# Softmax of two attentions: the row maximum subtracted by VectorE, or given to ScalarE's exponential as its bias

## The diff under test

The maximum is written negated (`negate=True`), and VectorE's subtraction is left out for all groups of both attentions. ScalarE computes the exponential directly from PSUM, one instruction for each head, with the negated maximum of the head as its per-partition bias. The factor 8^-0.5, which was the `scale` of the exponential, moves into the masks that the keys are multiplied with (`heads4s` in place of `heads4`), for the cross-attention of the second layer too. The other attentions keep their subtraction and one exponential for each group. The order in which the instructions are woven and the places of the filler products are new for all engines.

```diff
+SHIFTED = {"L1_attn": (0, 1, 2, 3), "L2_attn": (0, 1, 2, 3)}
+
+
+def HEADS_STEPS(block):
+    return merged(STEPS, dict(s_sub=QUARTERS - len(SHIFTED.get(block, ()))))
...
-TURNS = [[2, 2, 1, 2, 1, 2, 1, 1, 1, 1, 2, 2, 1, 6, 1, 1, 1, 1, 1, 1, 1, 1, 1, 1, 1, 1, 1, 5, 1, 1, 3, 2, 1, 2, 1, 1, 3, 2, 3,
...
+TURNS = [[0, 1, 1, 1, 3, 3, 1, 2, 3, 3, 1, 6, 1, 1, 4, 1, 1, 1, 1, 7, 4, 2, 1, 1, 1, 1, 1, 1, 2, 3, 4, 2, 2, 5, 2, 1, 1, 3, 1,
...
-HUMS = ['1000110001101001000111001111111110001110111111110111000101000111100111111100110000000111110000000000000000000000000000000001100010001111100000000000000000100010010000100000010101100000001010000000000000010011000010000',
...
+HUMS = ['0000001000010000000110111111110000000110111111111111000111000001100111011100010000101010000000000000000000000000000000000000001101011011111000000000000000001000000000000000001101100110001101000000000100001110010100000',
...
+                    elif t in c.shifted:
+                        act.wait_ge(*at("s_max", t + 1))
+                        for j in range(HQ):
+                            keys = slice(j * c.nk, (j + 1) * c.nk)
+                            ins = nc.scalar.activation(z.p[:, t, keys], z.bank[t][:, keys], of_table(ACT.Exp),
+                                                       bias=z.smx[:, t, j:j + 1])
+                            if j == HQ - 1:
+                                ins.then_inc(z.sem["p_ready"], 1)
+                            else:
+                                yield
                     else:
-                        act.wait_ge(*at("s_sub", t + 1))
+                        act.wait_ge(*at("s_sub", t + 1 - len([q for q in c.shifted if q < t])))
                         pv = z.p[:, t, 0:4 * c.nk]
-                        nc.scalar.activation(pv, pv, of_table(ACT.Exp), scale=c.scale).then_inc(z.sem["p_ready"], 1)
+                        nc.scalar.activation(pv, pv, of_table(ACT.Exp)).then_inc(z.sem["p_ready"], 1)
...
-                    nc.vector.tensor_reduce(z.smx[:, t, :], scores(t), AX.X, ALU.max).then_inc(z.sem["s_max"], 1)
+                    nc.vector.tensor_reduce(z.smx[:, t, :], scores(t), AX.X, ALU.max, negate=t in c.shifted).then_inc(z.sem["s_max"], 1)
                     yield
-                if t >= 1:
+                if t >= 1 and t - 1 not in c.shifted:
                     dve.wait_ge(*at("s_max", t))
                     nc.vector.tensor_tensor(z.p[:, t - 1, 0:4 * c.nk].rearrange("p (j k) -> p j k", j=4), scores(t - 1),
...
-                    nc.scalar.mul(z.kTx[:, j, :], z.kT, heads4[:, j:j + 1]).then_inc(z.sem["k_ready"], 1)
+                    nc.scalar.mul(z.kTx[:, j, :], z.kT, heads4s[:, j:j + 1]).then_inc(z.sem["k_ready"], 1)
...
-                    h4 = heads4s if pre == "L0x" else heads4
+                    h4 = heads4 if pre == "L2a" else heads4s
```

More of the change, by code:

```diff
@@ L130 @@
 LNT = merged(LN, dict(xnT_psum=1, xnT_ready=1))
-STEPS = dict(k_ready=1, v_ready=1, s_psum=4, s_max=4, s_sub=4, p_ready=4, pt_psum=4, pt_ready=4, o_psum=2, o_recip=1, o_ready=1)
+SHIFTED = {"L1_attn": (0, 1, 2, 3), "L2_attn": (0, 1, 2, 3)}
+def HEADS_STEPS(block):
+    return merged(STEPS, dict(s_sub=QUARTERS - len(SHIFTED.get(block, ()))))
+STEPS = dict(k_ready=1, v_ready=1, s_psum=4, s_max=4, p_ready=4, pt_psum=4, pt_ready=4, o_psum=2, o_recip=1, o_ready=1)
 CROSS = dict(k_ready=3, q_psum=1, q_ready=1, k_psum=1, v_psum=1)
@@ L147 @@
                                             y_psum=1, h_res=1, x_done=1)),
-    "L0_xattn": merged(dict(xs_ready=1), LNT, STEPS, END, CROSS, dict(s_mask=4)),
+    "L0_xattn": merged(dict(xs_ready=1), LNT, HEADS_STEPS("L0_xattn"), END, CROSS, dict(s_mask=4)),
     "L0_ffn": merged(LNT, dict(r_psum=1, r_step=7, y_psum=1, x_done=1)),
-    "L1_attn": merged(dict(xs_ready=1), LNT, STEPS, END, dict(k_ready=3, q_psum=1, q_ready=1, k_psum=1, v_psum=1, rope=5)),
-    "L1_xattn": merged(dict(xs_ready=1), LNT, STEPS, END, CROSS),
+    "L1_attn": merged(dict(xs_ready=1), LNT, HEADS_STEPS("L1_attn"), END, dict(k_ready=3, q_psum=1, q_ready=1, k_psum=1, v_psum=1, rope=5)),
+    "L1_xattn": merged(dict(xs_ready=1), LNT, HEADS_STEPS("L1_xattn"), END, CROSS),
     "L1_ffn": merged(times(LN, 4), dict(xnT_psum=4, xnT_ready=4, y_psum=6, h_res=2, xs_ready=1, x_done=1, c_psum=5, c_ready=5)),
-    "L2_attn": merged(dict(xs_ready=1), LNT, STEPS, END, dict(oT_ready=1, k_ready=4, smp_psum=2, smp_ready=2, q_psum=1, q_ready=1, smps_psum=4, smp_red=1, step_done=3,
+    "L2_attn": merged(dict(xs_ready=1), LNT, HEADS_STEPS("L2_attn"), END, dict(oT_ready=1, k_ready=4, smp_psum=2, smp_ready=2, q_psum=1, q_ready=1, smps_psum=4, smp_red=1, step_done=3,
                                             mT_psum=1, top=9, sel_psum=1, k_psum=1, v_psum=1,
@@ L187 @@
 V_BIAS = ["L0x", "L1a", "L1x", "L2a"]
-TURNS = [[2, 2, 1, 2, 1, 2, 1, 1, 1, 1, 2, 2, 1, 6, 1, 1, 1, 1, 1, 1, 1, 1, 1, 1, 1, 1, 1, 5, 1, 1, 3, 2, 1, 2, 1, 1, 3, 2, 3,
[19 rows of a table removed]
-HUMS = ['1000110001101001000111001111111110001110111111110111000101000111100111111100110000000111110000000000000000000000000000000001100010001111100000000000000000100010010000100000010101100000001010000000000000010011000010000',
-        '00001000000000001001000000110101100000001000001010001000011000000000001000000000000000000000000000000000000000000000101100010001111100000000000010000000000000001000000000000100000100100000100000011111101']
+TURNS = [[0, 1, 1, 1, 3, 3, 1, 2, 3, 3, 1, 6, 1, 1, 4, 1, 1, 1, 1, 7, 4, 2, 1, 1, 1, 1, 1, 1, 2, 3, 4, 2, 2, 5, 2, 1, 1, 3, 1,
[20 rows of a table added]
+HUMS = ['0000001000010000000110111111110000000110111111111111000111000001100111011100010000101010000000000000000000000000000000000000001101011011111000000000000000001000000000000000001101100110001101000000000100001110010100000',
+        '01000000000010101000110001001100001100000100000000100100100000001000000011000000000000000000000000000000000000000000001100010000000010000000000000000000000100001000100110000010000100000000000001101101001']
 HUM_START = 8
@@ L534, in build, with __init__ @@
         class Heads:
-            def __init__(self, name, pre, nk, scale, kind, mask=False):
-                self.name, self.pre, self.nk, self.scale, self.kind, self.mask = name, pre, nk, scale, kind, mask
+            def __init__(self, name, pre, nk, kind, mask=False, shifted=()):
+                self.name, self.pre, self.nk, self.kind, self.mask, self.shifted = name, pre, nk, kind, mask, shifted
                 self.window, self.cross = kind == "window", kind == "cross"
@@ L540, in build @@
         HEADS = {
[L541 to L545, removed]
+            "L0_attn": Heads("L0_attn", "L0a", S, "window"),
+            "L0_xattn": Heads("L0_xattn", "L0x", SC, "cross", mask=True),
+            "L1_attn": Heads("L1_attn", "L1a", S, "rope", shifted=SHIFTED["L1_attn"]),
+            "L1_xattn": Heads("L1_xattn", "L1x", SC, "cross"),
+            "L2_attn": Heads("L2_attn", "L2a", S, "top", shifted=SHIFTED["L2_attn"]),
         }
@@ L781, in keys_act @@
                                      bias=kb4[:, KBIAS.index(c.pre), j:j + 1],
-                                     scale=(heads4s if c.mask else heads4)[:, j:j + 1]).then_inc(z.sem["k_ready"], 1)
+                                     scale=heads4s[:, j:j + 1]).then_inc(z.sem["k_ready"], 1)
         def values_act(act, c, at, z):
```

## The computation

```python
scores = einsum("qd,kd->qk", q, k) * 8 ** -0.5
p = softmax(scores)          # exp(scores - max) / sum
o = p @ v
```

## Baseline

| | before |
|---|---|
| time, median of 3 runs (lowest to highest) | 233.84 us (233.71 to 235.18) |
| the profiled execution | 233.78 us |
| its span on the slowest core (core 5); on the others | 232.0 us; 229.2 to 230.5 us |
| granted TensorE clock, core 5; the other cores | 0.985; 1.000 |
| busy: TensorE, VectorE, ScalarE, GpSimd | 217.7, 149.9, 113.5, 40.2 us |
| filler products (L484) | 112, 33.6 us busy |
| chain of waits, by engine | TensorE 71%, VectorE 19%, ScalarE 4%, issue 3%, GpSimd 2% |

### One profiled run, no edit

The page is one execution under the profiler, slowest core; times in us unless marked ns, Lnnn a source line. Parts: engine busy times, 40 slices in busy tenths (PEclk is TensorE's granted clock), DMA queues, the critical chain, the costliest instruction groups (busy, mean ns, idle before and its releaser), DMA issues.

```text
span 232.0 us, 5327 instructions; the slowest of 8 cores (229.2 to 232.0 us)
## 1 busy us (share of the span) xinstructions
PE 217.7 (94%) x2047; PEld 160.9 (69%) x2047; DVE 149.9 (65%) x491; ACT 113.5 (49%) x294; POOL 40.2 (17%) x93
## 2 busy tenths in 40 slices
PE   7989989979999997999999999799999998999995
PEld 3456447658999762775877545457897785769995
DVE  5275798763880289959554458994697246667654
ACT  2554567134220146958834454645369745454331
POOL 4054510200000030020042120002445230110000
PEclk9999999999999999999999999859999999999999
DMA  6999989950000097000000000000000000000000
GB/s 136 295 312 326 340 245 275 316 187 3 3 1 0 3 301 242 3 3 1 3 0 3 1 0 1 3 0 3 0 3 0 3 0 1 3 0 0 4 0 24
DMA packets 4615, 17.65 MB, mean 76 GB/s; under 512 B 1259, under 2 KB 2155, under 8 KB 3822
## 3 DMA queue, kind: packets, MB, share of 16 engines
q1 hardware_dynamic: 4590, 17.31, 24.3%
HBM read 17.13 MB, written 0.13 MB: 74 GB/s over the span
## 4 chain that ended last, share of the span: by engine, by line
PE 71%; DVE 19%; ACT 4%; issue 3%; POOL 2%; POOLq 0%; DVEq 0%
PE ps L603 9%; PE ps L595 7%; PE ps L484 6%; PE ps L1039 5%; PE ps L561 4%; PE ps L1093 3%; PE ps L1320 3%; PE ps L1339 3%; PE ps L1340 3%; DVE smx L689 3%; DVE p L693 2%; DVE p L1874 2%; PE ps L496 2%; PE ps L1496 2%; PE ps L2211 2%
## 5 line engine op out<-in xcount | busy, mean ns | idle before, releaser
L465 POOL TENSOR_TENSOR rstd<-mv,neghalf 128x1 f32<-128x1 f32 x34 | 18.8, 554 | 134.3 <-DVE mv L461 129.5
L484 PE MATMUL ps<-zeros_bf 128*128 128x512 bf16 x112 | 33.6, 384 | 0.0
L595 PE MATMUL ps<-consts,p 128*128 128x128 f32 (+1 forms) x128 | 21.1, 293 | 2.7 <-ACT p L660 2.4
L595 PEld LDWEIGHTS ps<-consts,p 128*128 128x128 f32 (+1 forms) x128 | 14.5, 148 | 10.2 <-ACT p L660 6.6
L660 ACT ACTIVATE p<-p 128x308 f32<-128x308 f32 (+1 forms) x32 | 16.9, 544 | 9.0 <-DVE p L693 8.5
L667 ACT COPY pT<-ps 77x512 f32<-77x512 f32 (+1 forms) x32 | 17.7, 579 | 4.0 <-PE ps L595 3.9
L689 DVE TENSOR_REDUCE smx<-ps 128x4 f32<-128x308 f32 (+1 forms) x32 | 18.1, 575 | 0.3
L693 DVE TENSOR_TENSOR p<-ps,smx 128x308 f32<-128x308 f32 (+1 forms) x32 | 17.9, 573 | 0.0
L603 PE MATMUL ps<-pT,spread 128*32 128x128 f32 (+1 forms) x320 | 17.0, 290 | 0.0
L1039 PE MATMUL ps<-p,w_all 128*128 (+1 forms) x128 | 16.4, 278 | 0.0
L484 PEld LDWEIGHTS ps<-zeros_bf 128*128 128x128 bf16 x112 | 11.5, 106 | 6.8 <-issue 2.5
(11 more groups left out here) (359 smaller groups left out, 467.9 us busy)
## 6 DMA issues: line engine op xcount, KB each, us to landing
w_all<-in_w SPq DMA_DIRECT2D x4, 1536.0 KB, 16.5
w_all<-in_w SPq DMA_DIRECT2D x1, 3076.0 KB, 12.5
w_all<-in_w SPq DMA_DIRECT2D x1, 2048.0 KB, 15.7
w_all<-in_w SPq DMA_DIRECT2D x5, 256.0 KB, 10.3
w_all<-in_w SPq DMA_DIRECT2D x1, 768.0 KB, 9.2
w_all<-in_w SPq DMA_DIRECT2D x1, 512.0 KB, 6.1
wide_bias<-in_wide_bias SPq DMA_DIRECT2D x1, 384.0 KB, 7.0
wt<-in_qw SPq DMA_DIRECT2D x1, 384.0 KB, 4.0
```

What stands on the lines that cost most here:

```text
L465: nc.gpsimd.tensor_tensor(z.rstd, z.mv[:, 1:2], neghalf[:, :], ALU.pow).then_inc(z.sem["rstd"], 1)
L484: nc.tensor.matmul(z.bank[bank][:, a:512], zeros_bf[:, 0:128], zeros_bf[:, a:512], start=True, stop=True)
L595: ins = nc.tensor.transpose(z.bank[t][0:c.nk, j * S:(j + 1) * S], z.p[:, t, j * c.nk:(j + 1) * c.nk], ident)
```

## On the chip

Change in run time: -2.9%.

The changed kernel takes **227.62 us** (median of 4 runs, 227.54 to 227.80), the kernel before 234.45 us in the same comparison; the ratio is 0.971 with a 95% interval of 0.967 to 0.975. It is 2.9% faster, and its cores lie close together: spans of 224.9 to 225.6 us, where those of before lay between 229.2 and 232.0 us.

The account below looks back on a forecast made before the run. The prediction took the kernel, where the change acts, to be bound by VectorE and the handoffs behind it. It summed 233.8 + 1.5 (second layer's attention) - 1.8 (third layer's) = 233.5 us, range 230.0 to 236.8 us.

Parts of the forecast that it names:

- VectorE stops being the limit of the third layer's attention: Third layer's attention, 137 to 156 us: VectorE falls from 17.4 to 12.0 of 19 us, ScalarE rises to 16.2.
- The gain there, put at 1.8 us: Third layer's attention: -1.8 us, from VectorE no longer being the limit and a possible return of the slowest core's clock.
- The new weaving order and filler places, priced at nothing: Whole kernel: the prediction's sum has no term for a new instruction order or new filler places.
- The second layer's attention, put at +1.5 us: Second layer's attention, 86 to 102 us: VectorE falls to 8.9 us, ScalarE rises to 16.5 of 16 us; +1.5 us.
- work slips into the cross-attention behind it: Second layer: some ScalarE work beyond the 16 us stretch moves into the next attention, where TensorE is busier; within the +1.5 us.
- The cost on ScalarE, put at 0.65 us for a group, 10.4 us in all: Both attentions: four exponentials of 128 columns replace one of 0.63 us, +0.65 us a group, 5.2 us of ScalarE each.
- VectorE's relief: Both attentions: 16 subtractions of 0.67 us removed, 5.4 us of VectorE in each.
- The clock, named as a chance: Third layer's attention, slowest core: granted clock of 0.57 between 148 and 156 us may return when TensorE waits less.
- TensorE carries 71% of the chain of waits, but much of that is filler: Where the change acts: TensorE waits, and much of its 71% of the chain of waits is filler.
- The rival on the slower side: ScalarE hands 128-key groups on late; 3.5 of 5.2 us onto second layer's path, third gains nothing: 237.3 us; slower by over 1%: 0.28.

## Review

### Why the prediction missed

The prediction was 233.5 us, within 230.0 to 236.8; 227.6 us lies below that range.

**Main cause of the result.** (An attention's length is measured here from VectorE's last write of `x` in the block before it to its own last write of `x`.) The third layer's attention was held by VectorE, which did maximum, subtraction and the top-score search for both batches: on a core at full clock it was busy 13.76 of 14 us between 141 and 155 us. Without the 8 subtractions there, and with an order and filler places made for the new balance, that attention takes 20.5 us instead of 24.4 us, and 26.5 us on the slowest core, whose clock had fallen to 1.2 GHz within it. With the same 8 x 0.67 us of VectorE work put back as instructions that nobody waits for, it took 25.0 us at full clock and the kernel 234.3 us: 6.7 us of the 6.8 us gone, 4.5 of them by VectorE's time at full clock, the rest where the clock fell again. The freed time is needed but does not suffice: without the subtractions, but in the old order, the attention took 23.4 us.

**VectorE stops being the limit of the third layer's attention: right.** With the subtractions and single exponentials put back there alone the kernel took 235.2 us, the time before, though under tables that were not made for them. In the changed kernel ScalarE is the fuller engine, busy 13.99 of 14 us between 141 and 155 us, VectorE 12.75.

**The gain there, put at 1.8 us: far too small.** It was 3.9 us at equal clock and 6.0 us on the slowest core. The parts of the 3.9 us, in the order in which the runs add them: 1.0 us by the new instructions in the old order (24.4 to 23.4 us), 1.9 us by the new order (to 21.5 us), 1.0 us by the new filler places (to 20.5 us). Only the first of these, and the return of the clock, were in the sum; and these two alone gave 3.1 us on the slowest core (26.5 to 23.4 us), not 1.8.

**The new weaving order and filler places, priced at nothing: this is the step that failed.** The sum went by instructions in the old order, and for that it was close: the changed attentions in the old order and with the old filler places took 232.7 us, and there the two attentions cancel at full clock (+1.2 and -1.0 us), so that only the clock gained. The diff replaced both tables too. The new order with the old filler places brought 231.25 us, and the new filler places 227.6 us. Of these 5.1 us, 2.8 lie in the third layer's attention, about 0.5 each in the second layer's attention and cross-attention, and 0.8 in the first layer's cross-attention (18.3 to 17.5 us), which the changed instructions do not touch. The parts in the two cross-attentions the new tables bring with the old instructions too (17.6 and 15.8 us); the rest they do not: so combined, the kernel took 239.3 us. Up to 2 us of that may be the place of the subtraction, which waited there for the maximum right ahead of it (an estimate: 16 times 0.13 us, from starts 0.73 us apart instead of 0.60). In the old order the last eight exponentials of the third layer's attention started 2.5 us after the last maximum was ready, behind eight others, a wait of 0.60 us for TensorE and two copies; in the changed kernel they start at once.

**The second layer's attention, put at +1.5 us: the mechanism held in the main.** ScalarE became full (15.50 of 16 us busy), and with the new instructions in the old order the block took 1.2 us more. That work slips into the cross-attention behind it was not seen: it took 16.3 us as before. In the changed kernel the attention is +0.7 us, and the cross-attention -0.5 us; with the old filler places the cross-attention again took 16.3 us. So the changed instructions pay in one of the two attentions only.

**The cost on ScalarE, put at 0.65 us for a group, 10.4 us in all: too high.** Its busy time rose by 120.9 - 113.5 = 7.4 us, 0.46 us for a group. The estimate came from four instructions in 1.28 us that read SBUF and had a per-partition scale; the exponentials from PSUM with a per-partition bias are eight in 2.18 us. The Trainium skill, page "ScalarE: Activation LUTs", section "What ACT_TABLE_LOAD costs", gives an instruction with a per-partition bias 280 ns + 0.833 ns for each column, and about 93 ns of overlap between neighbours. An estimate from that page for 128 columns is 387 ns alone and 294 ns in a row. The trace has 0.41 us for a single one that stands between two copies (at 149.09 us after), and in a row (2.18 - 0.41) / 7 = 0.25 us; the measurement decides, and the overlap here is about 0.16 us. VectorE's relief was over-sized in the same way: 16 subtractions at 10.7 us, where its busy time fell by 149.9 - 141.4 = 8.5 us.

**The clock, named as a chance: it came back in full.** The slowest core's 2.1 us were regained with the new instructions alone, when all eight cores were at 1.00. It was lost again on all eight cores with the third layer's old instructions, and on five with the VectorE work that nobody reads. The old filler places alone did not bring the fall back. What decides whether a core's clock falls stays open: with that VectorE work core 0 had TensorE busy only 6.13 of 8 us between 148 and 156 us, against 7.96 in the changed kernel, and kept its clock of 1.000.

**"TensorE carries 71% of the chain of waits, but much of that is filler": a misreading.** The page of the profile before has, in that chain, `PE ps L484 6%`: the filler products are 6% of the span, the rest of the 71% is other work.

**The rival on the slower side (ScalarE hands each group on late, 237.3 us): not what happened, but its premise is real.** ScalarE is now a limit in both attentions. In the third layer's, 8 copies of 128 x 512 that nobody reads, one ahead of each group's exponentials, cost 3.9 us at full clock and 6.1 us of the kernel's time; they lengthen each group's path as well as fill ScalarE.

**What stays open.** The old order was not run with the new filler places, so the split between the two tables depends on which is added first. No run changed the third layer's attention and left the second layer's as it was. The stretch up to the first layer's cross-attention differs by about a microsecond from core to core in every kernel, for which no run looked for a cause.

### What to carry to other kernels

When a change moves work between engines in a kernel with a fixed order, price two things: the instructions in the old order, and what a new order can make of the idle time that they leave; here the first gave 2.5 us, all of it by the clock, and the second 5.1 us, while the old instructions under the new tables took 4 us more than before. Find the stretch in which an engine is busy all the time and move work off it there: the same edit, with its new order, gave 3.9 us where VectorE was busy 13.76 of 14 us, and cost 0.7 us in the other attention, where VectorE was busy 14.26 of 16 us and ScalarE became full. To test whether freed time of an engine is what was gained, give it the same work again with nobody waiting for it, and do the same on the engine that took the work over: here both cost nearly the whole gain.

### What the runs showed of the hardware

- TensorE at 1.2 GHz for part of one block cost 2.1 us on one core of eight. That core's span, 232.0 us, was 1.5 us above that of the next slowest (230.5 us), and the slowest core counts.
- The fall of the clock is not the same on the cores of one run, though all run the same program: with the added VectorE work three cores stayed at 1.000 and five fell to 0.978 to 0.985, with lengths of the same stretch from 25.0 to 27.5 us.
- Filler products on TensorE are not free at full clock: 102 such products in new places instead of 112 in the old ones changed the kernel by 3.6 us with no change of the granted clock. No run tells their number from their places.
- Four ScalarE instructions of 128 columns from PSUM, with a per-partition bias, follow each other by 0.25 us; one of 512 columns from SBUF took 0.63 us. Splitting a group in four cost 0.46 us of ScalarE's time.
